# A gated attention block with a routed feed-forward: another order of work at the end of each group, layer-norm rows on ScalarE, expert tiles without a loop

## The edit

Three parts. First, the order of the tail: two of the four value products stand ahead of the transpose of the maxima; head outputs 0, 1 and 2 are transposed back together, and 3 after the next value product; VectorE takes the statistics of the next group's x behind the chunks and not in chunks 10 to 14, and the logits behind the divisions; routing, ranks and the transposes of x2 stand some chunks later; the output product waits for each low part by itself. Second, the rows of the first layer norm are written by ScalarE, behind the values, and not by GpSimd. Third, the expert tiles are written out, and the registers of each four tiles are loaded at the first of them.

```diff
-        RANKS_AT = 10
-        X2_AT = {11: 1, 13: 0}
+        ROUTE_AT = 3
+        RANKS_AT = 11
+        X2_AT = {12: 1, 14: 0}
...
-            with eng.Fori(1, TILES // BODY - 1) as it:
-                words, held = load_words(it * (BODY // PACK) + (-1), BODY // PACK + 1), {}
-                for u in range(BODY):
-                    fstep(tiles(looped(it, u), words, -1, held))
...
+            for t in range(-lead, TILES + 4):
+                if experts and 0 <= t < TILES and t % PACK == 0:
+                    words[t // PACK] = load_row(eng, 0, t // PACK, 1, E ** PACK - 1)[0]
+                fstep(tiles(t))
...
# GpSimd
-                    wait(pool, s_["xt_ready"], nxt.count(2))
-                    carry(s.par)
-                    for b in range(GB):
-                        last = g_.tensor_scalar(xn[:, b, :], xin[:, b, :], rs1[:, b:b + 1], ve1[:, b:b + 1],
-                                                ALU.mult, ALU.add)
-                    last.then_inc(s_["xn_done"], 1)
...
# ScalarE, behind the values and ahead of expert_raw
+            def xn_rows(nxt):
+                act.wait_ge(s_["ln1_sm"], nxt.count(4, 4))
+                wait(act, s_["xt_ready"], nxt.count(2))
+                for b in range(GB):
+                    last = a_.activation(xn[:, b, :], xin[:, b, :], ACT.Identity, bias=ve1[:, b:b + 1], scale=rs1[:, b:b + 1])
+                last.then_inc(s_["xn_done"], 1)
...
+                if s.plus(4).real():
+                    xn_rows(s.plus(4))
...
# VectorE: bn_stats of x2 one chunk later, route from chunk 3
-                    if nxt.real() and c == 10:
-
-                        dve.wait_ge(x_in[nxt.par], nxt.halved(16, 16))
-                        wait(dve, s_["xn_done"], nxt.count(1))
-                    if nxt.real() and 10 <= c < 14:
-                        x_stats(c - 10)
...
-                    if nxt.real() and c == 14:
-                        stats_2(st1, mv1, "ln1_st", "ln1_mv", nxt, 0)
-                if f.real():
-                    logits(f)
+                if nxt.real():
+
+                    dve.wait_ge(x_in[nxt.par], nxt.halved(16, 16))
+                    wait(dve, s_["xn_done"], nxt.count(1))
+                    for b in range(GB):
+                        x_stats(b)
+                    stats_2(st1, mv1, "ln1_st", "ln1_mv", nxt, 0)
...
-                    for half in range(2):
-                        for b in (2 * half, 2 * half + 1):
+                    for part in ((0, 1, 2), (3,)):
+                        for b in part:
...
+                if f.real():
+                    logits(f)
...
# TensorE
+                if a.real():
+
+                    if g.real():
+                        pe.wait_ge(s_["exp_done"], g.count(CHUNKS, CHUNKS))
+                    elif p.real():
+                        wait(pe, s_["v_done"], p.count(2, 2))
+                    values(0)
+                    values(1)
+                if n1.real():
+                    max_t(n1, a, f)
                 if g.real():
                     wait(pe, s_["s_max"], CHUNKS * GROUPS if not n1.real() else n1.count(CHUNKS, CHUNKS))
                     heads_back(0)
                     heads_back(1)
+                    heads_back(2)
+                if a.real():
+                    values(2)
+                if g.real():
+                    heads_back(3)
...
-                    pe.wait_ge(s_["at_lo"], g.count(2, 2))
...
+                    for t in range(KT):
+                        pe.wait_ge(s_["at_lo"], g.count(2, t + 1))
+                        for b in range(GB):
+                            tok = slice(b * P, (b + 1) * P)
+                            for n, (i, j) in enumerate(THREE):
+                                last = t_.matmul(M[b // 2][:, (b % 2) * D:(b % 2) * D + D], at[:, i, t, tok], wo_s[:, j, t, :],
+                                                 start=(t == 0 and n == 0 and b % 2 == 0),
+                                                 stop=(t == KT - 1 and n == 2 and b % 2 == 1))
+                            if t == KT - 1 and b % 2:
+                                last.then_inc(s_["y_ready"], 1)
```

More of the change, by code:

```diff
@@ L285, in tiles_schedule, with tiles @@
         def tiles_schedule(eng, fstep, lead, experts=(), scale=1):
-            def tiles(at_, words, first, held):
+            words, held = {}, {}
+            def tiles(t):
                 def get(d):
-                    t = at_(d)
-                    if t is None:
+                    j = t + d
+                    if not 0 <= j < TILES:
                         return None
-                    j = t[3]
                     if d in experts and j not in held:
-                        word = words[j // PACK - first]
-                        held[j] = eng.snap(((word >> (5 * (j % PACK))) & (E - 1)) * scale)
-                    return (t[0], t[1], t[2], held.get(j))
-                return get
[L302 to L319, removed]
-            with eng.Fori(1, TILES // BODY - 1) as it:
-                words, held = load_words(it * (BODY // PACK) + (-1), BODY // PACK + 1), {}
-                for u in range(BODY):
-                    fstep(tiles(looped(it, u), words, -1, held))
[L324 to L327, removed]
+                        held[j] = eng.snap(((words[j // PACK] >> (5 * (j % PACK))) & (E - 1)) * scale)
+                    return (j, j % NG, j // NG, held.get(j))
+                return get
+            for t in range(-lead, TILES + 4):
+                if experts and 0 <= t < TILES and t % PACK == 0:
+                    words[t // PACK] = load_row(eng, 0, t // PACK, 1, E ** PACK - 1)[0]
+                fstep(tiles(t))
         @block.sync
@@ L905, in step @@
                         max_chunk(n1, c)
-                    if f.real() and c < GB:
-                        v_.bn_stats(st2[:, c, :], x2[:, f.par, c, 0:D]).then_inc(s_["ln2_st"], 1)
-                    if f.real() and c == GB:
+                    if f.real() and 1 <= c <= GB:
+                        v_.bn_stats(st2[:, c - 1, :], x2[:, f.par, c - 1, 0:D]).then_inc(s_["ln2_st"], 1)
+                    if f.real() and c == GB + 1:
                         wait(dve, s_["xn2_done"], f.count(1))
                         stats_2(st2, mv2, "ln2_st", "ln2_mv", f, 1)
-                    if r.real() and c < 6:
-                        route(r, c)
+                    if r.real() and 0 <= c - ROUTE_AT < 6:
+                        route(r, c - ROUTE_AT)
                     if a.real() and c - 1 in XN_AT:
@@ L1219, in step @@
                         x2_t(a, f, r, X2_AT[c])
-                if n1.real():
-                    max_t(n1, a, f)
                 def heads_back(b):
@@ L1228, in heads_back, with values @@
                     last.then_inc(s_["o_ready"], 1)
+                def values(b):
+                    tok = slice(b * P, (b + 1) * P)
+                    last = split_matmul(ST[b // 2][:, (b % 2) * D:(b % 2) * D + D],
+                                        [(ys[:, j, tok], wv_s[:, i, t, :]) for i, t, j in
+                                         ((0, 0, 0), (1, 0, 0), (0, 0, 1), (0, 1, 2), (1, 1, 2))])
+                    if b % 2:
+                        last.then_inc(s_["v_ready"], 1)
+                if a.real():
[7 more added lines that the diff above has]
+                    max_t(n1, a, f)
                 if g.real():
@@ L1241, in step @@
                     last.then_inc(s_["lg_ready"], 1)
[L1243 to L1260, removed]
                 if g.real():
@@ L1268, in step @@
                 if a.real():
-                    values(1)
+                    values(3)
                 if g.real():
-                    pe.wait_ge(s_["at_lo"], g.count(2, 2))
                     if f.real():
```

## The computation

```python
def _L0_xattn_ref(x, y, wq, bq, wk, bk, wv, bv, wo, bo):
    q = (x @ wq + bq).reshape(B, Sq, H, D).transpose(0, 2, 1, 3)
    k = (y @ wk + bk).reshape(B, -1, H, D).transpose(0, 2, 1, 3)
    v = (y @ wv + bv).reshape(B, -1, H, D).transpose(0, 2, 1, 3)
    scores = jnp.einsum('bhqd,bhkd->bhqk', q, k) / jnp.sqrt(jnp.asarray(D, x.dtype))
    out = jnp.einsum('bhqk,bhkd->bhqd', jax.nn.softmax(scores, axis=-1), v)
    return out.transpose(0, 2, 1, 3).reshape(B, Sq, E) @ wo + bo
def _L0_ffn_ref(x, router_w, router_b, weights1, bias1, weights2, bias2):
    logits = x_flat @ router_w.T + router_b
    routed_idx = jnp.argmax(logits, axis=-1)
    # the chosen expert's relu(relu(x @ w1 + b1) @ w2 + b2), 256 -> 64 -> 256
    ...
x = x + jnp.tanh(g_xattn[0]) * _L0_xattn_ref(_layernorm(x), ctx_768, ...)
x = x + jnp.tanh(g_ffn[0]) * _L0_ffn_ref(_layernorm(x), ...)
```

## Where the time went without the edit

| | |
|---|---|
| median of 3 runs | 900.42 us (899.01 to 905.54) |
| profiled execution, its time | 900.43 us |
| its span | 898.6 us |
| TensorE busy in the span | 666.1 us (74%) |
| VectorE | 576.1 us (64%) |
| ScalarE | 469.9 us (52%) |
| GpSimd | 459.9 us (51%) |
| 40 to 630 us: TensorE, VectorE, ScalarE busy of 590 us | 478.96, 395.91, 313.81 us |
| granted clock of TensorE, 40 to 630 us and 700 to 898.6 us | 0.91 and 0.76 |
| TensorE's score products (L1099), idle before them | 44.7 us, of it 39.6 released by VectorE's maxima |
| share of the span's chain: x statistics (L823), second statistics (L907) | 2%, 2% |

### Its profile

One profiled execution on the slowest core, in us unless ns is written; L12 is line 12 of the kernel. 1 busy time (PEld: TensorE's weight loads), 2 busy tenths in 40 slices (PEclk: granted clock), 3 DMA queues, 4 the chain that ended last, 5 costly groups with the idle time before them and its releaser, 6 DMA issues.

```text
span 898.6 us, 22923 instructions
## 1 busy us (share of the span) xinstructions
PE 666.1 (74%) x7430; PEld 401.8 (45%) x7431; DVE 576.1 (64%) x1575; ACT 469.9 (52%) x997; POOL 459.9 (51%) x690
## 2 busy tenths in 40 slices
PE   0556898878878878888788797788415768788783
PEld 0323455446454454454545544445303445355541
DVE  2236677776867768668667676553443668778682
ACT  3232766555645655456456555445103567677672
POOL 3543475575466664654666643144231446656464
PEclk9967999999889999999999998879655677878695
DMA  3596866465563664655636624101034434434330
GB/s 112 135 186 153 207 165 132 138 159 138 147 166 104 158 137 147 155 134 158 166 102 163 150 85 102 49 26 48 4 119 155 130 103 118 127 110 125 102 103 1
DMA packets 77860, 110.48 MB, mean 123 GB/s; under 512 B 11558, under 2 KB 64443, under 8 KB 74688
## 3 DMA queue, kind: packets, MB, share of 16 engines
q1 hardware_dynamic: 70080, 92.23, 41.3%
q0 software_dynamic: 7680, 16.93, 5.3%
HBM read 70.68 MB, written 42.27 MB: 126 GB/s over the span
## 4 chain that ended last, share of the span: by engine, by line
PE 30%; DVE 28%; issue 19%; POOL 11%; another core or an unknown queue 4%; ACT 3%; DMA 2%; POOLq 1%; SPq 1%; ACTq 0%
PE M L1198 17%; DVE mx L836 10%; POOL out L611 7%; DVE xt L865 6%; PE S L1099 4%; PE AV L1121 4%; DVE ot L946 2%; DVE st L823 2%; DVE st L907 2%; POOL carry_p L484 2%; DMA w2r<-w 2%; PE S L1266 1%; DVE pick L885 1%; DVE x L959 1%
## 5 line engine op out<-in xcount | busy, mean ns | idle before, releaser
L836 DVE TENSOR_REDUCE mx<-S 128x4 f32<-128x512 f32 x256 | 174.0, 682 | 54.6 <-PE S L1099 54.0
L664 ACT ACTIVATE pt<-ST 128x512 f32<-128x512 f32 x256 | 150.8, 600 | 66.5 <-PE ST L1105 64.6
L1099 PE MATMUL S<-kstk,qstk 48*128 48x128 f16 x1024 | 106.8, 230 | 44.7 <-DVE mx L836 39.6
L1121 PE MATMUL AV<-pt,v 128*18 128x128 f32 x2048 | 109.1, 293 | 5.6 <-ACT pt L664 5.1
L1099 PEld LDWEIGHTS S<-kstk,qstk 48*128 48x128 f16 x1024 | 60.9, 98 | 114.9 <-DVE mx L836 73.8
L484 POOL TENSOR_TENSOR carry_p<-zero_e 128x1 f32<-128x1 f32 x97 | 23.2, 239 | 167.1 <-DVE posi L858 84.0
L1105 PE MATMUL ST<-qstk,kstk 49*128 49x128 f16 x1024 | 106.4, 228 | 0.5 <-ACT pt L664 0.5
L1198 PE MATMUL ST<-qs,w1s 128*128 128x128 f16 x576 | 72.0, 264 | 17.9 <-ACT yin L773 8.6
L765 ACT CAST qs<-S 128x256 f16<-128x256 f32 x96 | 35.6, 371 | 86.0 <-PE S L1304 83.6
L1304 PE MATMUL S<-ident,yin 128*128 128x128 f32 x192 | 49.0, 347 | 39.1 <-DVE yin L1023 24.6
L590 POOL DMA_INDIRECT expert_rows<-x,posi x64 | 63.4, 991 | 17.2 <-issue 17.2
(11 more groups left out here) (184 smaller groups left out, 1535.5 us busy)
## 6 DMA issues: line engine op xcount, KB each, us to landing
x<-expert_rows SPq DMA_DIRECT2D x96, 130.0 KB, 2.1
xin<-x SPq DMA_DIRECT2D x16, 512.0 KB, 6.1
yin<-ctx_t SPq DMA_DIRECT2D x16, 512.0 KB, 7.1
q_image<-qs SPq DMA_DIRECT2D x64, 128.0 KB
k_image<-ks SPq DMA_DIRECT2D x64, 128.0 KB
qstk<-q_image SPq DMA_DIRECT2D x32, 256.0 KB, 5.2
kstk<-k_image SPq DMA_DIRECT2D x32, 256.0 KB, 7.7
xres<-x SPq DMA_DIRECT2D x16, 512.0 KB, 4.5
```

The costliest lines, as they stand in the source:

```text
L664: a_.activation(pt[:, c % NPT, :], ST[c % 2][:], ACT.Exp, scale=0.25 / (WS * WS)).then_inc(s_["exp_done"], 1)
L836: v_.reduce_max(mx[:, b, CH * cc:CH * cc + CH], S[(c + 1) % 2][:].rearrange("p (h t) -> p h t", h=CH), X).then_inc(s_["s_max"], 1)
L1099: last = t_.matmul(S[(c + 1) % 2][:, cols], qstk[row:row + STACK, n1.tri, hp, tok], kstk[row:row + STACK, n1.tri, hp, tok], start=True, st ...
L1121: last = t_.matmul(AV[b % 2][32 * i:32 * i + VW, cc * P:(cc + 1) * P], v[:, g.tri, h:h + VW], pt[:, c % NPT, i * P:(i + 1) * P], start=Tru ...
```

## Forecast, written ahead of the run

A chain through all engines, no single one, bounds the groups' tail. Gains of 3.45 less 1.2 give 2.2 us a turn, 33 us over some 15 turns, cut to 25; tiles add 6: 869 us, from 848 to 893.

## On the chip

Run time went down by 6.2%.

The new kernel takes 844.55 us (median of 10 runs, 842.1 to 852.93), the kernel before 903.07 us over its 10 runs. The ratio is 0.9376, with a 95% interval of 0.9341 to 0.941: faster by 6.2%, or some 56 us (58.5 us between the two medians). Two launches among the experiments, one of 1299.99 us with the tail's order put back and one of 2735.96 us of the kernel before, lie far outside all others and are left out.

What follows compares the result with a forecast made beforehand.

Steps and rivals of the forecast that it cites:

- Routing's move: Groups' chunks: routing leaves a turn's first chunks for those where TensorE bounds, saving 0.5 us a turn.
- Statistics of x out of the chunks: Groups: the next group's statistics leave the chunk chain, about 1 us a turn, for VectorE's idle time in the tail.
- The tail's new order: Groups' tail: early value products and normalisation save 1.3 us a turn; output products after the first low part, 0.65 us.
- The rows on ScalarE: Groups' tail: ScalarE takes GpSimd's rows, estimated 1.7 us, delaying weights and next exponentials; charged 1.2 us a turn.
- The cut from 33 to 25 us: Groups: the summed gain over some 15 turns was reduced because TensorE is already busy for 81% of this stage.
- Written-out tiles: Expert stage: removing three holes at loop-body ends saves some 3 us each, 9 in all; scattered word loads return 3.

## Looking back

### Why the prediction was wrong: routing's move was taken for a quarter of its worth

The forecast was 869 us, with a range of 848 to 893 us; the kernel takes 844.55 us. The direction was right and the gain too small: 31 us forecast (25 from the groups and 6 from the expert tiles, taken off 900 us) against the 56 to 58 us measured.

The main cause of the gain is the later place of routing (with the second statistics one chunk later). VectorE's routing steps leave the first chunks of a turn, where VectorE gated TensorE, for chunks 3 to 8. Made alone in the kernel before, this took 874.98 us, a ratio of 0.9701; undone alone in the new kernel, it took 876.64 us instead of 844.55 us. Either way it is some 27 to 32 us.

The forecast, step by step:

- **Routing's move, 0.5 us a turn, some 8 us in all: wrong, it is about 30 us.** This is the step that failed most. The forecast counted a fraction of VectorE's own time there. It missed that one of the steps met GpSimd: the comparison of the logits took 1.04 to 1.06 us in 11 of the 16 turns and about 0.27 us where GpSimd was quiet, and this stood in the chain of waits. With routing early and GpSimd's two weight subtractions moved away, the kernel took 866.38 us instead of 876.64 us, so the meeting is about 9 us. It missed also the lower clock of TensorE behind these waits: between 190 and 520 us the first six query products of a turn took 2.1 to 2.7 us in eight of ten turns of the kernel before, at a mean granted clock of 0.50 to 0.68, and 1.47 us at 1.00 in every turn with routing's move alone. An estimate from these two traces: of the 2.9 us a turn that the move alone saves (36.2 to 33.3 us), the comparison is 0.8 us and the slower query products are 0.9 us; the remaining 1.2 us were not split.
- **Statistics of x out of the chunks, a gain of 1 us a turn: wrong in sign.** With them alone back in the chunks the kernel took 835.26 us, 9 us less, or 11 us by its ratio of 0.9252. VectorE did have idle time in the tail, but TensorE finished its transposes there later: the tail's stretch from the transposes of the maxima to those of the attention takes 3.9 us without the statistics and 6.1 us with them. Why is open. With the statistics in the chunks, routing early and ranks and x2 one chunk earlier the stretch is 5.7 us, so their place is not the whole reason.
- **The tail's new order, 1.3 and 0.65 us a turn, some 29 us in all: about the right size.** With the old order alone put back the kernel took 869.82 us, so it is worth some 24 us, with 10 us to either side. The mechanism of the forecast, value products in TensorE's wait for the last maximum, worked only while the statistics stayed in the chunks: there, with routing late on both sides, the new order took the stretch from 6.3 to 3.9 us and the turn from 33.3 to 31.3 us, 2.0 us against the 1.95 us forecast. With the statistics in the tail that wait is gone, and the transposes of the maxima trail the last maximum by 1.5 us. The stretch stayed at 6.1 us; the old order beside the moved statistics makes it 7.7 us.
- **The rows on ScalarE, a charge of 1.2 us a turn, some 18 us: wrong, within 0.8% it is nothing.** With them back on GpSimd the kernel took 842.7 us at a ratio of 0.9372, against 0.9376. ScalarE's first exponentials did start late, behind 1.9 to 2.1 us of these rows. The charge took that delay at face value, while VectorE's maxima and low parts held TensorE for almost as long in the same chunks: the query products start 4.0 us behind a turn's first maximum with the rows on ScalarE and 3.8 us without.
- **The cut from 33 to 25 us because TensorE was busy for 81% of the stage: wrong.** The last write of x2 came 35.7 us earlier. TensorE's busy time hardly changed (474.3 of 557 us, before 478.96 of 590 us), so what went was its idle time, and its busy share rose to 85%.
- **Written-out tiles, 9 us less 3 us for register loads: rather too small, within what could be measured.** With the loop back the kernel took 854.54 us; the traces put the part at 7 to 10 us, the timed runs at 10 to 14 us with some 9 us to either side. No trace shows the 3 us for the loads: where the tiles are written out each engine has 24 loads of 0.3 to 0.6 us and no pause like the loop's beside them.

The parts, each by the ratio it loses when undone, are 0.033 for routing, 0.027 for the tail's order, 0.016 for the tiles, 0.000 for ScalarE's rows and -0.012 for the statistics: their sum of 0.064 is near the 0.0624 measured, though the two larger ones are known to about 0.01 each. The errors of the forecast cancelled in part. Too low by some 54 us in all were routing (22), the charge for ScalarE (18), the cut (8) and the tiles (6); too high by some 31 us were the statistics (26) and the tail's order (5). That the forecast missed by only 25 us is partly luck.

Here is the meeting in the kernel before, in its timeline: GpSimd's second subtraction and, at the same time, VectorE's comparison.

```profile
407.71 1.16 POOL L562 TENSOR_TENSOR w2s<-w2r,w2s 128x512 f16<-128x512 f32 x1
407.96 1.04 DVE L885 TENSOR_TENSOR pick<-lg,lmax 128x128 f32<-128x128 f32 x1
```

The comparison ends at 409.00, just behind GpSimd at 408.87. In all 11 turns in which the two overlap it ends 0.14 to 0.15 us behind GpSimd, by the unrounded times; in the other five it takes 0.27 to 0.30 us. The maximum and the statistics ahead of it, each with one input, took their usual 0.68 and 0.42 us. The Trainium skill, "SBUF — State Buffer", section "SBUF: two separate sides", says that a VectorE operation with two SBUF inputs and a GpSimd operation that reads SBUF compete for a shared port pair as for an exclusive lock, and the loser waits for the whole instruction; the trace agrees with that rule, since GpSimd's subtraction starts first (407.71), the comparison ends just behind its end in each of these turns, and it takes 0.27 us when GpSimd is quiet.

### What to carry to other kernels

Where two engines hand a buffer back and forth in every step, look for the steps in which the slower engine gates, and take from these steps first what has slack: moving the same 0.3 us operations by three chunks was worth 3%. Read an operation's min, median and max: a median far above the min (1.04 against 0.27 us) can point to a neighbour that runs at the same time, and here moving either of the two freed it. Idle time of an engine in a tail is not free room: test each part of a combined change alone, since here one part cost 9 to 11 us under cover of the others, and another, the tail's new order, worked as planned only without it.

### What the runs showed of the hardware

- TensorE's clock fell where it had been waiting for VectorE in the head of a turn. The window of 405.9 to 413.5 us of the kernel before, with its waits for the maxima, has a mean granted clock of 0.78, a mixture of 1.2 and 2.4 GHz; the corresponding 6.3 us of the new kernel have 1.00. The turn's first six query products took 2.32 us in the chain of waits of the first window and 1.41 us in that of the second.

```profile
405.90:413.50 7.60, 5.73 (x68) 2.60 (x66) 7.60 (x21) 3.45 (x7) 2.91 (x4) 0.78 0.75 230
```

```profile
383.70:390.00 6.30, 5.56 (x86) 2.83 (x85) 6.21 (x14) 5.05 (x11) 3.16 (x3) 1.00 0.83 262
```

- In part the low clock has moved with the wait: two windows of the new kernel's tail, where TensorE had just waited 1.65 us for the divisions, have 0.54 and 0.61.

```profile
377.00:379.00 2.00, 2.00 (x11) 1.82 (x12) 0.47 (x2) 0.83 (x2) 0.00 (x0) 0.54 1.02 172
379.00:381.00 2.00, 2.00 (x13) 1.47 (x12) 0.98 (x2) 2.00 (x5) 0.98 (x1) 0.61 1.15 197
```

- VectorE's comparison of two SBUF operands took 0.27 us alone and up to 1.19 us beside a GpSimd subtraction of 1.16 us; the maximum, with one input, kept its 0.68 us.
- TensorE's transposes of the head outputs were reported done later in some kernels than in others, at the same pace of issue. VectorE's waits for them sum to 42.0 us over the new kernel, to 22.1 us with the statistics of x in the chunks, and to 53.2 us with the statistics in the chunks and routing early. So the statistics in the tail are not what sets it alone. What does stays open; no run was made for it.
